# Downs held back and run ahead around the exponentials, and a round's two GpSimd products in one block

## What was changed

Four things are changed.

- **Downs.** A table `OWED` says, around an exponential at step t, how many downs TensorE is behind the rule: 1, 2, 3 and 4 in t-3 to t, as before, then 1 in t+1 and one *ahead* of the rule from t+2 to t+5. So t+1 holds four downs, t+2 three, t+3 to t+5 one each, and t+6 none.
- **Where exponentials go.** The step must now also have no ScalarE work planned in t-2 to t, a planned VectorE load of at most `EXP_LOAD = 800` in t-3 to t, and no segment start in a wider stretch. After it is chosen, t-1 and t are closed to VectorE work too. Heads are planned before the rounds of the batch ahead of them, so scans of those rounds can still be put into t-3 and t-2. By the planner's rules the exponentials now stand at steps 105, 184, 280, 379, 489, 585, 696 and 792.
- **Rounds.** `q_state` of a round and `k_v` of the next stand one behind the other in one block of three steps, with `num_add` behind them; before they were two blocks of two steps each, at least ten steps from one k_v to the next (`PACE`, which goes). The loads `k_rep` and `q_rep` of a round are issued six steps ahead of its block instead of four.
- **Distances.** `watt_T` and `proj_k` are planned a step later behind what they wait for, `wo` a step later behind `att_out`, and `att_out` a step later behind the last round.

```diff
-PACE = 10
+OWED = {-3: 1, -2: 2, -1: 3, 0: 4, 1: 1, 2: -1, 3: -1, 4: -1, 5: -1}
+EXP_LOAD = 800
...
     for i, w in enumerate("qkvo"):
-        t = take(t + 2, "watt_T", i)
+        t = take(t + 3, "watt_T", i)
...
-            t = take(t + 3, "proj_k", a)
+            t = take(t + 4, "proj_k", a)
...
-        while (t - LAG + 4) % NC < 8 or any(load[t + k] or act_at[t + k] for k in range(1, 4)):
+        while (any((t + k - LAG) % NC == 0 for k in range(-4, 8))
+               or any(load[t + k] for k in range(1, 4)) or any(act_at[t + k] for k in range(-2, 4))
+               or sum(load[t + k] for k in OWED if k <= 0) > EXP_LOAD):
             t += 1
         act_at[t].append(("exp", b))
-        load.update({t + k: SPARE for k in range(1, 4)})
+        load.update({t + k: SPARE for k in range(-1, 4)})
...
-        for d in range(D):
-            r = b * D + d
-            v = gpsimd(max(v, begin + PACE * d), "k_v", r, 2)
-
-            if d > 1:
-                pool_at[v - 2].append(("num_add", r - 1))
-            sp_at[max(v - 6, stored)].append(("k_rep", r))
-            sp_at[max(v - 6, stored)].append(("q_rep", r))
+        v = gpsimd(v, "k_v", b * D, 2)
+        sp_at[max(v - 6, stored)] += [("k_rep", b * D), ("q_rep", b * D)]
+        for r in range(b * D, (b + 1) * D):
             for j in range(BB):
                 v = vector(v, "kv_scan", BB * r + j, 2 * T + 64, True)
-            v = gpsimd(v, "q_state", r, 2)
+            if (r + 1) % D:
+                v = gpsimd(v, "q_state", r, 3)
+                pool_at[v - 3].append(("k_v", r + 1))
+                if r % D:
+                    pool_at[v - 3].append(("num_add", r))
+                sp_at[max(v - 9, stored)] += [("k_rep", r + 1), ("q_rep", r + 1)]
+            else:
+                v = gpsimd(v, "q_state", r, 2)
         pool_at[v + 1].append(("num_add", r))
-        u = v + 4
+        u = v + 5
...
-            t = take(t + 1, "wo", a, "att_resid")
+            t = take(t + 2, "wo", a, "att_resid")
...
-    down_in = defaultdict(list)
-    later = {}
-    for n in range(NU):
-        later[n + LAG] = n + LAG + (n % NC == 0 or n == NU_A)
+    owed = defaultdict(int)
     for t in exp_at:
-        later.update({t - 3: t + 1, t - 2: t + 1, t - 1: t + 2, t: t + 2})
-    for n in range(NU):
-        down_in[max(later[n + LAG], max(down_in, default=0))].append(n)
+        owed.update({t + k: n for k, n in OWED.items()})
+    down_in, made = defaultdict(list), 0
+    for t in range(LAG, LAST):
+        while made < min(NU, t - LAG + 1 - owed[t]) and not (t == made + LAG and (made % NC == 0 or made == NU_A)):
+            down_in[t].append(made)
+            made += 1
+    assert made == NU
```

## The program it belongs to

```python
x = x + 0.5 * ffn(layernorm(x), Wg, Wu, Wd)     # 8 experts, 128 -> 512 -> 128
x = x + attention(layernorm(x), Wq, Wk, Wv, Wo, bo)
x = x + 0.5 * ffn(layernorm(x), Wg, Wu, Wd)

# ffn: sum over the experts of (silu(x @ wg) * (x @ wu)) @ wd
# attention, 16 heads of 8, by token: phi = elu + 1
S = S + phi_k[:, None] * v[None, :];  z = z + phi_k
out = (phi_q @ S) / (phi_q . z + 1e-5)
```

## Where the time went without the edit

| | us |
|---|---|
| time, median of 3 runs | 2085.11 (2084.63 to 2085.51) |
| the profiled execution | 2084.94 |
| its span, first to last instruction | 2083.2 |
| busy: TensorE | 2058.8 (99%) |
| busy: VectorE | 1691.2 (81%) |
| busy: ScalarE | 1410.5 (68%) |
| busy: GpSimd | 635.5 (31%) |

### Its profile

One profiled execution on the slowest core, in us unless ns is written; L12 is line 12 of the kernel. 1 busy time (PEld: TensorE's weight loads), 2 busy tenths in 40 slices (PEclk: granted clock), 3 DMA queues, 4 the chain that ended last, 5 costly groups with the idle time before them and its releaser, 6 DMA issues.

```text
span 2083.2 us, 29456 instructions
## 1 busy us (share of the span) xinstructions
PE 2058.8 (99%) x9588; PEld 941.1 (45%) x9588; DVE 1691.2 (81%) x2832; ACT 1410.5 (68%) x2466; POOL 635.5 (31%) x537
## 2 busy tenths in 40 slices
PE   8999999999999999999999999999999999999999
PEld 4444444444444444444444444444444444444444
DVE  8777787888788878887988788878888788887776
ACT  6766767666776676668666766686667666666665
POOL 6511123232323242433242324232433333431000
PEclk9999999999999999999999999999999999999999
DMA  7101244252524343424344344142533443641100
GB/s 210 23 13 21 53 97 84 68 108 53 107 74 93 83 87 92 103 66 92 90 88 90 79 102 106 34 86 75 118 76 83 116 97 84 134 83 36 21 11 16
DMA packets 198730, 163.98 MB, mean 79 GB/s; under 512 B 122160, under 2 KB 168880, under 8 KB 198576
## 3 DMA queue, kind: packets, MB, share of 16 engines
q1 hardware_dynamic: 173616, 124.35, 24.5%
q0 software_dynamic: 24960, 37.75, 10.8%
HBM read 94.70 MB, written 25.69 MB: 58 GB/s over the span
## 4 chain that ended last, share of the span: by engine, by line
PE 87%; DVE 5%; ACT 4%; issue 3%; POOL 1%; ACTq 0%; POOLq 0%; DVEq 0%
PE bank L564 10%; PE bank L551 9%; PE bank L553 9%; PE bank L577 9%; PE bank L552 9%; PE bank L579 9%; PE bank L578 9%; PE bank L566 9%; PE bank L565 9%; DVE bank L853 2%; DVE h_lo L859 1%; ACT silu_sb L666 1%; PE bank L636 1%; ACT h_hi L673 1%; ACT L666 0%
## 5 line engine op out<-in xcount | busy, mean ns | idle before, releaser
L666 ACT ACTIVATE silu_sb<-bank,scal 128x512 f32<-128x512 f32 x1024 | 704.3, 688 | 571.6 <-PE bank L553 567.7
L853 DVE SCALAR_TENSOR_TENSOR bank<-silu_sb,scal,bank 128x512 f32<-128x512 f32 x992 | 743.9, 750 | 371.2 <-ACT silu_sb L666 361.4
L859 DVE TENSOR_TENSOR h_lo<-bank,h_hi 128x512 f16<-128x512 f32 x992 | 678.2, 684 | 0.1
L673 ACT ACTIVATE h_hi<-bank 128x512 f16<-128x512 f32 x992 | 588.5, 593 | 6.4 <-DVE bank L853 4.9
L564 PE MATMUL bank<-xn,wu_hi 128*128 128x512 f16 x1024 | 388.8, 380 | 11.6 <-DVE h_lo L859 9.2
L577 PE MATMUL bank<-h_hi,wd_lo 128*128 128x512 f16 x1024 | 388.4, 379 | 1.5 <-DVE wd_lo L841 1.3
L551 PE MATMUL bank<-xn,wg_hi 128*128 128x512 f16 x1024 | 388.2, 379 | 0.8 <-DVE wg_lo L841 0.7
L565 PE MATMUL bank<-xn,wu_hi 128*128 128x512 f16 x1024 | 388.4, 379 | 0.0
L566 PE MATMUL bank<-xn,wu_lo 128*128 128x512 f16 x1024 | 388.4, 379 | 0.0
L552 PE MATMUL bank<-xn,wg_hi 128*128 128x512 f16 x1024 | 388.3, 379 | 0.0
L553 PE MATMUL bank<-xn,wg_lo 128*128 128x512 f16 x1024 | 388.3, 379 | 0.0
(11 more groups left out here) (128 smaller groups left out, 1342.4 us busy)
## 6 DMA issues: line engine op xcount, KB each, us to landing
arena<-rep_scratch SPq DMA_DIRECT2D x128, 512.0 KB, 7.0
arena<-arena POOLq DMA_DIRECT2D x56, 512.0 KB, 4.6
turn_scratch<-turn_sb SPq DMA_DIRECT2D x128, 64.0 KB, 1.9
x_tok<-turn_scratch POOLq DMA_DIRECT2D x32, 256.0 KB, 5.6
rep_scratch<-arena SPq DMA_DIRECT2D x16, 512.0 KB, 2.7
x_tok<-in_L_attn_x SPq DMA_DIRECT2D x16, 256.0 KB, 5.3
term_scratch<-arena SPq DMA_DIRECT2D x8, 512.0 KB, 3.4
arena<-term_scratch SPq DMA_DIRECT2D x8, 512.0 KB, 3.7
```

The costliest lines, as they stand in the source:

```text
L666: act.activation(silu_sb[:, n % 3, :], gate_ps[n % NG][:, :], ACT.Silu, scale=unscale[G[group(n)]]).then_inc(sem("silu"), 1)
L673: act.activation(h_hi[:, n % NH, :], up_ps[n % NUP][:, :] if n >= NC else h_sb(n), ACT.Copy).then_inc(sem("h_hi"), 1)
L853: dve.scalar_tensor_tensor(up_ps[n % NUP][:, :] if n >= NC else h_sb(n), silu_sb[:, n % 3, :], (h_scale if n >= NC else h_first)[group(n)] ...
L859: dve.tensor_tensor(h_lo[:, n % NH, :], up_ps[n % NUP][:, :], h_hi[:, n % NH, :], ALU.subtract).then_inc(sem("h_lo"), 1)
```

## Measured

New time over old: 0.9949, so faster.

The changed kernel takes 2074.83 us (median of 4 runs, 2073.43 to 2075.46) beside 2084.87 us before (4 runs, 2084.61 to 2085.51): a ratio of 0.9949, 95% interval 0.9937 to 0.9962. That is 10.0 us where the sum of the prediction was 12.1; 2072.8 us was 2.0 us too low, and the range 2066.0 to 2079.5 holds the time. The profiled execution took 2075.46 us, span 2073.7.

What follows compares the result with a forecast made beforehand. The prediction took TensorE's matmuls plus its late starts as the bound, 18.6 us winnable. Gains of 6.2, 4.2, 2.7 and 0.8 less 1.8 made 12.1 us, from 2084.94 to 2072.8 us, range 2066.0 to 2079.5.

Steps and rivals of the forecast that it cites:

- Behind the exponentials: Waits for h_lo at up(t+3) vanish through the seventh down and quieter places: gain 6.2 us, bounds 4.5 and 6.2.
- Ahead of them: Late ups in the short steps before exponentials mostly go, 1.6 of 5.8 us staying: gain 4.2, bounds 2 and 5.8.
- Given back: Step t+6 without a down makes ups late behind the first, fifth and sixth exponentials: 0.6 each, 1.8 us lost.
- paid back: Rival: all eight short steps t+6 cost 0.65 us and 2 us ahead of exponentials stay: 2078.2 us, chance 0.15.
- Distances: Weight transpose and output product, planned a step later, no longer wait: gain 2.7 us, bounds 0 and 2.7.
- Rounds and scattered places: With the new rounds, late starts at 17 scattered places fall from 3.9 to 3.1: gain 0.8 us, bounds -2 and 2.5.
- Everything goes: Rival: all 18.6 us of late matmul starts vanish: 2066.3 us, chance 0.11.
- Blocks hit VectorE: Rival: each of 56 GpSimd blocks delays one two-operand VectorE instruction by 0.19 us: 2082.1 us, no change, chance 0.07.

Runs made afterwards that it cites:

- the second trace: The changed kernel run and traced once more, nothing edited: median 2074.76 us, up(32) to up(1023) 1979.24 us.
- the guard: "Closed" with den, recip and every shift also kept out of the steps planned for a round's GpSimd products: 2071.01 us, ratio 0.9931.
- Closed: Changed kernel, one-down lead kept longer behind the first, fifth and sixth exponentials, scans barred from four steps ahead instead of two: 2077.00 us.
- old distances: The changed kernel with weight transpose, proj_k and output product planned a step earlier, as before the change: 2074.41 us, ratio 0.9948.

## Afterwards

### Why the prediction was right, and where it was off

- **Behind the exponentials** (6.2): 6.25, right, and for the reasons given. The experiments show who earns it: the places alone leave 2.30, the change without its lead 2.44, and the seventh down takes that rest.
- **Ahead of them** (4.2): 4.40. The scan in t-3 at the sixth cost 0.81, taken as 1.1:

```profile
1191.24 1.21 DVE L975 TENSOR_TENSOR_SCAN arena<-arena 128x512 f32<-128x512 f32 x1
```
```profile
1193.75 0.39 PE L574 MATMUL bank<-xn,wu_hi 128*128 128x512 f16 x1 [0.65 <-DVE h_lo L869]
```

- **Given back** (-1.8): -1.89, behind the first, fifth and sixth and nowhere else, so *paid back* falls. It stood at two ups, t+11 and t+12, where I had put most of it at one.
- **Distances** (2.7): 2.45 by waits; one output product still starts 0.27 us late. As an edit alone they brought 0.67 us.
- **Rounds and scattered places** (0.8): this step failed. The column did not move, 3.87 to 3.92 us, because a hit that I had priced at 0.15 to 0.3 cost 1.15. VectorE, GpSimd, TensorE:

```profile
903.50 1.24 DVE L985 TENSOR_SCALAR den_all<-den_all 128x128 f32<-128x128 f32 x1
```
```profile
902.16 2.50 POOL L1090 TENSOR_TENSOR arena<-arena 128x512 f32<-128x512 f32 x2
```
```profile
903.87 0.38 PE L574 MATMUL bank<-xn,wu_hi 128*128 128x512 f16 x1
906.97 0.39 PE L574 MATMUL bank<-xn,wu_hi 128*128 128x512 f16 x1 [0.99 <-DVE h_lo L869]
```

  The tensor_scalar of recip is 0.22 us alone; beside the second half of k_v it took 1.24, between den's reduce (1.96 us) and recip's reciprocal (0.95 us), which already filled VectorE there, and the up came 3.10 us behind the last instead of 1.94. I had looked for where den moves, not for how full its step is. The new rounds are not what it takes: with the places alone the same instruction lasted 1.24 us beside the products of the old rounds, and with the rounds alone the column fell to 3.22, near the 3.1 of the forecast.
- **The sum and the start-up.** By the account the terms brought 11.16 us, by up(32) to up(1023) 11.31, against 12.1: of the 2.0 us by which the forecast was low, 0.8 is these terms. The other 1.2 is left to the start-up, which I called untouched: it is untouched in its order, but by itself varies by 2.5 us from trace to trace, and I worked from one of its better ones. With before's start-up the profiled execution would have been at 2084.94 - 11.31 = 2073.63; it was 1.8 later, the second trace's 0.5 earlier.
- **Signs.** One missed: ups wait for h_lo in 11 visible places, where I had said some six; five of them are at the scattered places of the term that failed.
- **Rivals.** *Everything goes*: 7.4 us stayed; the guard leaves 4.2. *Blocks hit VectorE*: the mean was indeed small (shifts last 321 ns in the mean instead of 418), but the price of one hit is not 0.19 us. "Closed" shows one at 5.6, so the change was one scan away from losing half its gain. I had reasoned by the Trainium skill ("SBUF — State Buffer", section "Who interferes with whom") that four products in a row cost a shift one product at most. Most rows agree, up to 1.27 us; the 4.70 and 3.33 us above do not, and the measurement decides.

### What to carry over

When a stall can be met by moving it to a quiet place or by covering it, price both: here the place did most and the cover the rest, and the cover's debt should fall due where the other engines have time. A planner's order fixes who stands behind whom, not when a transfer's or another engine's work runs, so guard small instructions by dependence or order (the scan behind the shift), not by a step number. Parts that feed one scheduler have no price of their own: test the sum, and take the distance between two instructions past the start-up, which repeats here to 0.01 us, rather than medians.

### What was unexpected of the hardware

- A VectorE instruction with four elements can be held through a whole run of GpSimd products, 4.70 and 3.33 us, and not only through one. In both records the run starts while GpSimd's DMA issue ahead of it still lasts (1126.77 + 1.34 = 1128.11, first product at 1127.64), and pairs of products last 2.96 to 3.02 us instead of 2.49. Behind 100 us all other shifts, those that met products too, lasted 1.27 us at most. Whether the issue ahead is what makes the difference was not tried.
- After the 3.8 us of idle time above TensorE was granted half the clock for 3.4 us; behind waits of up to 1.6 us (old distances) the next matmuls came every 0.216 us.
- With one order of the program up to there, up(32) started anywhere between 83.10 and 85.62 us in 14 traces.
